# Two graph attention layers on one core: one even head of the second layer turned by a transposing transfer, and new orders in both layers

**Profile.** One profiled execution on the slowest core, in us unless ns is written; L12 is line 12 of the kernel. 1 busy time (PEld: TensorE's weight loads), 2 busy tenths in 40 slices (PEclk: granted clock), 3 DMA queues, 4 the chain that ended last, 5 costly groups with the idle time before them and its releaser, 6 DMA issues. The chain is left out here.

```text
span 922.5 us, 36852 instructions
## 1 busy us (share of the span) xinstructions
PE 882.1 (96%) x11700; PEld 715.1 (78%) x11700; DVE 852.0 (92%) x2900; ACT 829.6 (90%) x1800; POOL 736.8 (80%) x903
## 2 busy tenths in 40 slices
PE   8799999999999999999999999989999999999994
PEld 4577778777777877777787777778888888888883
DVE  5989999999999999999999998978899999999995
ACT  4888999999999999999999989878999999999994
POOL 5778889989988998998899888557777777777764
PEclk9999999999999999999999999999999999999998
DMA  6688897777777777777777798888877777777874
GB/s 197 132 136 145 144 158 160 155 157 159 152 159 156 162 155 157 157 153 159 157 162 153 158 146 139 144 133 131 143 158 151 161 149 162 151 161 149 161 141 103
DMA packets 476694, 139.95 MB, mean 152 GB/s; under 512 B 447200, under 2 KB 476384, under 8 KB 476640
## 3 DMA queue, kind: packets, MB, share of 16 engines
q1 hardware_dynamic: 476640, 139.26, 77.7%
HBM read 18.35 MB, written 12.58 MB: 34 GB/s over the span
## 5 line engine op out<-in xcount | busy, mean ns | idle before, releaser
L952 ACT ACTIVATE prob<-score_ps,low_max 128x256 f32<-128x256 f32 x768 | 320.6, 487 | 16.7 <-DVE low_max L1227 12.8
L1227 DVE CUSTOM_DVE_ANT_0 score_ps<-score_ps,mask 128x256 f32<-128x256 f32 x768 | 300.4, 451 | 3.5 <-PE score_ps L1390 3.2
L1310 PE MATMUL work_ps<-hT,w_hi 128*128 128x256 f16 x1536 | 263.5, 274 | 8.4 <-DMA hT<-h_split 3.4
L1310 PE MATMUL work_ps<-hT,w_lo 128*128 128x256 f16 x768 | 209.9, 273 | 0.0
L759 POOL TENSOR_TENSOR prob_split<-prob,prob_split 128x512 f16<-128x512 f32 x127 | 147.3, 1159 | 45.1 <-ACT prob_split L936 45.1
L1310 PEld LDWEIGHTS work_ps<-hT,w_hi 128*128 128x128 f16 x1536 | 141.1, 98 | 38.6 <-DVE qk_lo L1076 12.6
L1310 PE MATMUL work_ps<-wo_hi,attnT 128*128 128x256 f16 x768 | 137.1, 274 | 3.1 <-DMA attnT<-attn_split 2.5
L1310 PE MATMUL work_ps<-w_hi,hT 128*128 128x512 f16 (+1 forms) x512 | 134.4, 327 | 0.1
L1076 DVE SCALAR_TENSOR_TENSOR qk_lo<-work_ps,qk_hi 128x512 f16<-128x512 f32 x192 | 129.9, 677 | 4.7 <-ACT qk_hi L856 4.7
L856 ACT ACTIVATE qk_hi<-work_ps 128x512 f16<-128x512 f32 x192 | 116.5, 607 | 19.1 <-PE work_ps L1310 16.9
L936 ACT ACTIVATE prob_split<-prob 128x512 f16<-128x512 f32 x191 | 125.4, 656 | 1.1
(11 more groups left out here) (97 smaller groups left out, 2532.9 us busy)
## 6 DMA issues: line engine op xcount, KB each, us to landing
mid<-in_x SPq DMA_DIRECT2D x32, 256.0 KB, 2.8
out<-y_out SPq DMA_DIRECT2D x32, 256.0 KB, 2.3
mask_store<-mask_kept SPq DMA_DIRECT2D x32, 128.0 KB, 1.8
mask<-mask_store SPq DMA_DIRECT2D x32, 128.0 KB, 2.4
oddT<-prob_split SPq DMA_TRANSPOSE x191, 3.2
adj_in<-in_adj SPq DMA_DIRECT2D x32, 64.0 KB, 2.1
attnT<-attn_split SPq DMA_TRANSPOSE x95, 3.2
evenT<-even_split SPq DMA_TRANSPOSE x64, 3.3
```

The costliest lines, as they stand in the source:

```text
L952: e = nc.scalar.activation(prob[p % 2][b][:, qt, :], score_ps[p % 2][b][:, qt * NODES:(qt + 1) * NODES], ACT.Exp, bias=low_max[:, p % 2, b ...
L1227: e = nc.vector.tensor_tensor_reduce(sc, sc, mask[g.par][:, qt, :], -SCALE, BIG, ALU.add, ALU.min, low_max[:, p % 2, b, qt:qt + 1])
L1310: m = nc.tensor.matmul(dst, a, b, start=n == 0, stop=n == len(mms) - 1)
```

**Timings so far.**

- median of 3 runs: 926.93 us (925.98 to 927.78)
- profiled execution: its own time / its span: 924.23 us / 922.5 us
- PE busy: 882.1 us (96%), 11700 matmuls
- DVE busy: 852.0 us (92%)
- ACT busy: 829.6 us (90%)
- POOL busy: 736.8 us (80%)
- granted TensorE clock, mean: 0.995 of full speed
- transposing transfers: 191 `oddT`, 95 `attnT`, 64 `evenT`

**Computes.**

```python
h = (x - mu) * rsqrt(var + 1e-5) * gamma + beta            # first layer only; the second takes x itself
q, k, v = h @ Wq, h @ Wk, h @ Wv                           # 8 (then 4) heads of 64
s = einsum('bhid,bhjd->bhij', q, k) * 64 ** -0.5
p = softmax(where(mask, s, very_negative))                 # mask: adj | eye, then adj
o = einsum('bhij,bhjd->bhid', p, v).reshape(B, N, -1) @ Wo + bo
x = layernorm(x + o)
```

**Modification.** The even head of pair 0 of each graph of the second layer is split by ScalarE (high part) and VectorE (low part) from the probabilities in SBUF into `even_split0`, and a transposing transfer turns it into `evenT0`. Both buffers exist for pair 1 of the first layer. TensorE's transposes of that head and its eviction fall away; pair 1 stays on TensorE. The steps that it needs are those that the first layer uses already:

The orders of the steps on SP, GpSimd, ScalarE and VectorE change in both layers, and TensorE's in the second; in the first layer the TensorE step that is moved (`transpose_even` of pair p + 1) does nothing there, as that head goes by transfer. The diff, with the first layer's part of GpSimd left out:

```diff
--- before.py
+++ after.py
@@ -53,8 +53,8 @@
 PEEL = 4
 KEEP_BUSY = 6
 WARM_UP, WARM_AGAIN = 30, 4
-POOL_MOVED = (1,)
-MOVED = ((1, 3), ())
+POOL_MOVED = ((1,), ())
+MOVED = ((1, 3), (0,))
 POOL_ODD = ((1, 3), (0, 1))
 
 
@@ -621,18 +621,18 @@
                     for p in (0, 2):
                         if p == 0:
                             store_mask(Graph(it, 0))
-                            load_mask(Graph(it, 1))
                         if p == 2:
+                            load_adjacency(Graph(it, 2))
                             transpose_attention(last, 1)
                         if p == 0:
+                            load_mask(Graph(it, 1))
+                        transpose_odd(Graph(it, 0), p)
+                        if p == 0:
+                            transpose_even(Graph(it, 0), p + 1)
                             if not it.fixed or it.j >= -1:
                                 load_input(Graph(it, 3))
-                        transpose_odd(Graph(it, 0), p)
                         if p == 2:
                             transpose_input(Graph(it, 2))
-                            load_adjacency(Graph(it, 2))
-                        if p == 0:
-                            transpose_even(Graph(it, 0), p + 1)
                         transpose_odd(Graph(it, 0), p + 1)
                         if p == 0:
                             transpose_attention(last, 0)
@@ -642,15 +642,16 @@
                     p = 0
                     if Graph(it, -2).layer is LAYER1:
                         transpose_attention(Graph(it, -2), 0)
+                    transpose_input(Graph(it, 2))
                     load_mask(Graph(it, 1))
-                    transpose_input(Graph(it, 2))
                     transpose_odd(Graph(it, 0), p)
-                    transpose_odd(Graph(it, 0), p + 1)
+                    transpose_even(Graph(it, 0), p)
                     if last.layer is LAYER0:
+                        transpose_attention(last, 0)
                         transpose_attention(last, 1)
-                        transpose_attention(last, 0)
                     store(finished_graph(it))
                     load_input(Graph(it, 3))
+                    transpose_odd(Graph(it, 0), p + 1)
                 if it.fixed and it.j == -2:
                     load_late()
                 if it.fixed and it.j == PEEL - 1:
@@ -761,7 +762,7 @@
 
             def moved_low(g, p):
 
-                if not g.live or p not in POOL_MOVED:
+                if not g.live or p not in POOL_MOVED[g.layer.index]:
                     return
                 k = g.which(p)
                 pool.wait_ge(even_hi_done[k], g.n + 1)
@@ -817,24 +818,24 @@
...
                 else:
                     if Graph(it, -2).layer is LAYER1:
                         split_attention(Graph(it, -2), 0)
+                    split_input(after_next)
+                    odd_low(Graph(it, 0), 0)
+                    finish_statistics(finished_graph(it))
                     if last.layer is LAYER0:
                         split_attention(last, 0)
                     add_bias(last)
-                    split_input(after_next)
-                    odd_low(Graph(it, 0), 0)
+                    odd_low(Graph(it, 0), 1)
                     if last.layer is LAYER0:
                         split_attention(last, 1)
-                    finish_statistics(finished_graph(it))
-                    odd_low(Graph(it, 0), 1)
 
             over_graphs(pool, iteration)
 
@@ -1000,52 +1001,53 @@
                 last = Graph(it, -1)
                 if it.layer is LAYER0:
                     for p in (0, 2):
-                        if p == 2:
-                            split_attention(last, 1)
                         if p == 0:
                             split_attention(last, 0)
+                        high_parts(it, 2 * p - 1)
                         exponentials(Graph(it, 0), p, 0)
                         high_parts(it, 2 * p)
                         split_weights(it, p)
+                        even_high(*pairs_back(it, p + 1, 2))
                         exponentials(Graph(it, 0), p, 1)
                         even_high(Graph(it, 0), p)
                         odd_high(Graph(it, 0), p)
-                        even_high(Graph(it, 0), p + 1)
+                        exponentials(Graph(it, 0), p + 1, 0)
                         high_parts(it, 2 * p + 1)
-                        exponentials(Graph(it, 0), p + 1, 0)
                         if p == 2:
                             split_input(Graph(it, 2))
                         exponentials(Graph(it, 0), p + 1, 1)
                         split_weights(it, p + 1)
+                        high_parts(it, 2 * p + 2)
+                        odd_high(Graph(it, 0), p + 1)
+                        if p == 2:
+                            moved_high(Graph(it, 0), p + 1)
                         if p == 0:
                             moved_high(Graph(it, 0), p + 1)
-                        high_parts(it, 2 * p + 2)
-                        odd_high(Graph(it, 0), p + 1)
-                        if p == 0:
                             norm_input(Graph(it, 2))
                         if p == 2:
-                            moved_high(Graph(it, 0), p + 1)
                             finish_output(finished_graph(it), (0,))
+                        if p == 0:
+                            split_attention(last, 1)
+                        if p == 2:
                             finish_output(finished_graph(it), (1,))
-                        high_parts(it, 2 * p + 3)
                 else:
                     p = 0
                     split_attentions(it, 0)
-                    if Graph(it, -1).layer is LAYER1:
-                        even_high(*pairs_back(it, p + 1, 2))
+                    even_high(*pairs_back(it, p + 1, 2))
+                    high_parts(it, 2 * p - 1)
+                    split_input(Graph(it, 2))
+                    high_parts(it, 2 * p)
                     exponentials(Graph(it, 0), p, 0)
-                    high_parts(it, 2 * p)
                     exponentials(Graph(it, 0), p, 1)
-                    split_input(Graph(it, 2))
                     odd_high(Graph(it, 0), p)
+                    even_high(Graph(it, 0), p)
                     high_parts(it, 2 * p + 1)
-                    even_high(Graph(it, 0), p)
+                    moved_high(Graph(it, 0), p)
                     exponentials(Graph(it, 0), p + 1, 0)
                     high_parts(it, 2 * p + 2)
-                    split_attentions(it, 1)
                     exponentials(Graph(it, 0), p + 1, 1)
                     odd_high(Graph(it, 0), p + 1)
-                    high_parts(it, 2 * p + 3)
+                    split_attentions(it, 1)
                     finish_output(finished_graph(it), (0, 1))
 
             over_graphs(act, iteration)
@@ -1183,7 +1185,7 @@
 
             def moved_low(g, p):
 
-                if not g.live or not g.moved(p) or p in POOL_MOVED:
+                if not g.live or not g.moved(p) or p in POOL_MOVED[g.layer.index]:
                     return
                 k = g.which(p)
                 dve.wait_ge(even_hi_done[k], g.n + 1)
@@ -1260,41 +1262,41 @@
                         mask_pair(Graph(it, 0), p)
                         low_parts(it, 2 * p - 1)
                         mask_pair(Graph(it, 0), p + 1)
-                        invert_sums(*pairs_back(it, p, 2))
+                        even_low(*pairs_back(it, p + 1, 2))
                         low_parts(it, 2 * p)
                         split_weights(it, p)
+                        invert_sums(*pairs_back(it, p, 2))
                         normalise_pair(*pairs_back(it, p, 2))
                         odd_low(Graph(it, 0), p)
+                        low_parts(it, 2 * p + 1)
                         even_low(Graph(it, 0), p)
-                        low_parts(it, 2 * p + 1)
                         if p == (0 if it.fixed and it.j == FIRST_J else 2):
                             input_statistics(Graph(it, 3))
                         invert_sums(*pairs_back(it, p + 1, 2))
+                        low_parts(it, 2 * p + 2)
+                        normalise_pair(*pairs_back(it, p + 1, 2))
                         odd_low(Graph(it, 0), p + 1)
-                        even_low(Graph(it, 0), p + 1)
-                        low_parts(it, 2 * p + 2)
+                        split_weights(it, p + 1)
                         output_statistics(it, 2 * p + 2)
-                        normalise_pair(*pairs_back(it, p + 1, 2))
-                        split_weights(it, p + 1)
                         if p == 2:
                             moved_low(Graph(it, 0), p + 1)
                 else:
                     p = 0
                     if Graph(it, -1).layer is LAYER1:
+                        invert_sums(*pairs_back(it, p + 1, 4))
+                        low_parts(it, 2 * p - 2)
```

(21 more changed lines are left out.)

**After the run.** Change in run time: +0.81%.

The change made the kernel slower: 934.03 us (median of 4 runs, 930.82 to 940.04) against 926.5 us before, a ratio of 1.0081, 95% interval [1.0055, 1.0108]. The profiled execution took 930.82 us, with a span of 929.1 us, 6.6 us more than before.

The account below looks back on a forecast made before the run. TensorE sets the second layer's pace; once relieved, ScalarE (9.0 us a graph) and VectorE (8.8 to 9.35) leave about 9.2, 6 us less in all. First layer 0: 926.9 - 6 = 921 us, range 909 to 933.

Parts of the forecast that it names:

- which should still fit: Second layer: transposing transfers rise from four to five a graph, at a transfer share of 0.74 before, and still fit.
- TensorE's saving: Second layer: four of eight transposes leave TensorE, 0.63 us a graph, 20 us over 32 graphs if nothing else bound.
- ScalarE as the next limit: Second layer: ScalarE trades a 605 ns eviction for a 672 ns copy and then needs 9.0 us a graph.
- the 20 us: Second layer: TensorE's saved transposes over 32 graphs if nothing else bound; most not to be had, 6 us expected.
- the strongest way to the other side: Second layer: subtraction always long, nearly full VectorE adds waits of 0.2 us to every graph, giving 933 us.
- the slower side: Whole kernel: the change makes it slower, chance 0.23; the strongest way there gives 933 us.
- The 0 us allowed for the first layer: First layer: no work removed; new orders win at most 1% of some 550 us or lose that; 0 allowed.
- The new orders as such: Rival in the experiments: the new orders themselves cost the time, 931 to 938 us with the head back; no chance given.
- A late split of the moved head: Rival in the experiments, second layer: the moved head is split too late, time stays 930 to 938 us; no chance given.
- A bad place of the moved head in SP's list: Rival in the experiments, second layer: issued first, its wait goes, at most 9.1 us a graph, 922 us or less.
- The transfer engines: Rival in the experiments, second layer: transfer engines too busy at share 0.86, time stays 930 to 938 us; no chance given.

**Why the prediction was wrong.**

**The cause.** The queue of SP, which issues every transfer, was full. (The pace below is the time from one graph's output projection on TensorE to the next, over 19 graphs in the middle of the second layer.) In the second layer the kernel before issued four transposing and two plain transfers a graph, and SP waited 36.7 us of 230 for something to issue, which is 1.47 us in a graph of 9.24 us. The change adds a fifth transposing transfer, and from one such issue to the next SP needs about 1.6 us. So SP's list no longer fits into a graph of the old length: SP waited 0.5 us in 230 after the change, a graph took 9.53 us, and TensorE stood still once a graph for a transfer that had not been issued in time. In SP's timeline after the change two graphs in a row fill 19.03 us, 9.5 us a graph, with no wait between the issues: that is the pace. With the mask load and the output store of the second layer left out, 1.35 us a graph of SP's list, the pace fell from 9.53 to 9.12 us and the time from 934.0 to 925.6 us, with the moved head, its split and all the orders as they were. That run spares the transfer engines these bytes too; but with the two transfers kept and issued by GpSimd in a gap of its list, the share of the transfer engines rose to 0.91, and still SP waited again and the pace fell to 9.31 us.

**The step that failed.** The prediction said that the transfers rise from four transposes to five at a share of 0.74, "which should still fit". It looked at the share of the 16 transfer engines, which did fit: the share rose to 0.86, and the transfer of the moved head landed in 3.1 us, as other transposing transfers did before. What did not fit was the issuing, which no row of the prediction showed. By the waits of SP before the change the sum would have been 9.24 - 1.47 + 1.6 = 9.4 us a graph, an estimate already above the old pace, and with that the forecast of a gain would have gone.

**TensorE's saving.** Right in size: the transposes went from 32.0 to 15.0 us in 240 us. It was worth nothing, since TensorE spent it waiting; it was busy 94.12 of 100 us instead of 99.68. Even with the mask load and the output store left out, the gain on the kernel before was 0.12 us a graph and 0.2% in time, against the 0.63 us a graph that TensorE is spared.

**ScalarE as the next limit.** The prediction held that ScalarE's 9.0 us a graph would keep most of the 20 us away. With the two plain transfers left out, ScalarE was busy 96.48 of 100 us at a pace of 9.12 us, 8.8 us a graph, and waited for other engines 1.6 us in 200; TensorE was busy 97.73 of 100. That fits ScalarE as the next limit, but no run took work off it, so this is argued and not shown. The 9.0 us were some 0.15 us too long: the prediction read a pace of 9.4 us from 51 evictions in 240 us, where it was 9.24 us from one output projection to the next.

**VectorE and the strongest way to the other side.** The prediction gave 933 us for the slower side, close to the 934.0 us measured, but for another reason: a subtraction that is always long on VectorE. It took 682 ns on average in the second layer, not 1231, and VectorE went from 93.57 to 91.16 us busy in 100. GpSimd was busy 78.26 us in 100 there, so its being at work does not by itself bring the long form, as the prediction took it. The time agrees by chance; the mechanism was not at work.

**First layer and orders.** The 0 us allowed for the first layer held: the output projection of its 29th of 32 graphs begins 0.1 us apart in the two profiles. The new orders as such are no loss: with the head moved in the old orders the kernel took 941.8 us, 14.3 us more than before (927.5 us beside it) and 8 us more than with the new ones. They don't stand without the move either: with the head back on TensorE they took 1023.8 us, as both even heads then want the same PSUM tile at the wrong time.

**Rivals.** A late split of the moved head: SP's only wait in 230 us, 0.5 us, was for the output, and none for that split. A bad place of the moved head in SP's list: with that head issued ahead of the odd one TensorE's wait for it (12.0 us in 200) became one for the odd head (12.5 us), at the same pace of 9.53 us. The transfer engines: with the two plain transfers issued by GpSimd in a gap of its list and all bytes moved, SP waited again (18.0 us in 200), TensorE's wait for the moved head fell to 2.5 us and the pace to 9.31 us. That kernel still took 939.0 us: the transposing transfers of the attention output (`attnT`) landed in 4.0 us instead of 3.2, and TensorE waited for them (4.4 us in 200). In its profile the 4 us won over 19 graphs were lost again at the change of layers (3.6 us) and at the end (3.9 us). The Trainium skill, page "Trainium Kernel Development and Optimization", section Key Constraints, says that transfers issued from SP, ScalarE and GpSimd share the same 16 engines, and that issuing from several engines saves only the issuing time. The second half agrees with that run, as SP's waits came back while the transfers took no less time; that the engines are the same is not shown here, though the longer landing fits it.

**What stays open.** SP's spare time before the change gives 9.4 us by estimate, and its timeline after the change 9.5; the 0.1 us between was not taken apart. With the head moved in the old orders the pace was 9.89 us, of which SP waited 0.45 us for GpSimd's split of an odd head; what the new orders changed in that was not tested step by step. The four timed runs of the changed kernel spread from 930.8 to 940.0 us, more than the 925.98 to 927.78 of before. The stretch around the change of layers varied by 4.6 us between two kernels with the same instructions there (below), but of the four runs only the shortest was profiled, so that this is the reason for their spread is argued and not shown. A second queue for the transposing transfers was not tried.

**What to carry to other kernels.**

Count the issuing engine as an engine: before work is moved onto a transfer, read the waits of the queue that has to issue it, and compare the spare time per round (here 1.47 us) with the spacing of two such issues in the timeline (here 1.6 us). The share of the transfer engines (0.74 before) did not show it here. When a new wait names a transfer, look first at when it was issued and what its queue did until then, and only then at how long it took to land.

**What the runs showed of the hardware beyond expectation.**

In the second layer a transposing issue mostly holds SP for 1.23 to 1.28 us, and where SP waits for nothing the next issue starts about 1.6 us after it began, for each of the four buffers; a plain transfer of 128 or 256 KB holds it 0.34 to 0.40 us, with the next 0.65 to 0.7 us on. Issued by GpSimd at the start and the end of its iterations the same two took 572 and 786 ns of that engine.

TensorE's clock fell in a short lull. At the change of layers TensorE of the kernel after was busy 1.51 of 3 us, and its granted clock over the next 3 us was 0.52 of full speed, nearly the lower of its two levels (1.2 of 2.4 GHz); before the change the clock at the same place stayed at 1.00, though TensorE was busy only 1.63, 1.98 and 1.47 us of three stretches of 3 us there. Stretches of the kernel after (us; busy time with instructions of TensorE, its weight loads, VectorE, ScalarE and GpSimd; clock, share of the transfer engines, GB/s):

```profile
600.00:603.00 3.00, 1.51 (x29) 1.36 (x30) 2.93 (x9) 2.97 (x8) 0.91 (x1) 0.91 0.94 181
603.00:606.00 3.00, 3.00 (x21) 1.65 (x18) 1.37 (x3) 3.00 (x7) 1.41 (x2) 0.52 1.15 154
```

and of the kernel without the plain transfers, which has the same instructions there:

```profile
606.00:609.00 3.00, 0.76 (x4) 0.59 (x5) 2.23 (x9) 0.68 (x2) 1.15 (x1) 0.66 0.95 182
609.00:612.00 3.00, 3.00 (x22) 1.78 (x19) 0.37 (x1) 1.00 (x3) 0.00 (x0) 0.50 0.97 190
612.00:615.00 3.00, 3.00 (x41) 2.53 (x37) 1.47 (x6) 1.69 (x4) 1.20 (x2) 0.70 0.06 21
```

The same change of layers, from the output projection of the first layer's 30th graph to that of the 31st, took 23.1 us in the one and 27.7 us in the other. The lower clock is a part of that; TensorE also waited there for the transfer of one graph's input, 3.6 us instead of 1.3. How the 4.6 us divide was not taken apart.
